# Linear attention with queries projected feature-major: SiLU written twice, partitions swapped by two DMAs a tile

### Which function is being tuned?

```python
def _lrpe(t, theta, offset=0):
    n = t.shape[-2]
    idx = (jnp.arange(n) + offset).reshape(1, -1, 1)
    ang = theta * idx
    return jnp.concatenate([t * jnp.cos(ang), t * jnp.sin(ang)], axis=-1)
q = jax.nn.silu(x @ Wq)
k = jax.nn.silu(x @ Wk)
v = x @ Wv
q, k, v = (split(q), split(k), split(v))      # 16 heads of 16 features
q = _lrpe(q, theta)
k = _lrpe(k, theta)
energy = jnp.einsum('bhnd,bhmd->bhnm', q, k) * mask
out = jnp.einsum('bhnm,bhmd->bhnd', energy, v)
out = out.transpose(0, 2, 1, 3).reshape(b, n, d)
out = out @ Wo
gate = jax.nn.sigmoid(x @ G1 @ G2)
out = out * gate
out = (out - mu) / jnp.sqrt(var + EPS) * gamma + beta
```

### What was edited?

Queries are projected with features on partitions and tokens along the row, from a copy of the query weights whose columns are put in even and odd order. ScalarE writes their SiLU twice, once per table half. Two DMAs per tile swap even and odd partitions between the copies. VectorE multiplies the result by tables that are stored by feature as well, and its product is the transposed query itself. Keys keep their way, with sine and cosine now alternating. The tables by feature are made in the experts' stage: a transpose on VectorE and four DMAs of 128-byte pieces per turn, 16 turns. Gamma and beta load later, as their space holds the transposed table. The query transposes and their copy are gone.

```diff
@@ experts: sync
+                        e.wait_ge(S["cTst"], 16 * SPLIT * TURNS)
                         wide.start(e)
...
+                    for u in turn(h, 8):
+                        e.wait_ge(S["csT"], u + 1)
+                        for a in range(SPLIT):
+                            e.dma_start(by_feature(rows(by_dim, u), a), csT[BLOCK * a:BLOCK * a + BLOCK, :].rearrange(
+                                "j (c r i) -> j c r i", c=4, r=4)).then_inc(S["cTst"], 16)
@@ experts: ScalarE and VectorE
-                e.activation(cs[:], red[:], ACT.Sin).then_inc(S["cs"], 1)
+                    e.wait_ge(S["csT"], u)
+                e.activation(cs[:].rearrange("p (n x) -> p x n", x=2), red[:], ACT.Sin).then_inc(S["cs"], 1)
...
+            for u in turn(h, 9):
+                e.wait_ge(S["cs"], u + 1)
+                if u >= 1:
+                    e.wait_ge(S["cTst"], 16 * SPLIT * u)
+                e.transpose(csT[:], cs[:]).then_inc(S["csT"], 1)
@@ attention_recurrence: sync
+                for i in tile(s, 4, NT):
+                    e.wait_ge(S["qks"], i + 1)
+                    for y in range(2):
+                        e.dma_start(B[i % 2]["q2"][1 - y:P:2, :, y, :],
+                                    B[i % 2]["q2"][y:P:2, :, y, :]).then_inc(S[f"qd{i % 2}"], 16)
...
+                    e.dma_start(CQ[u % 2][:], rows(by_dim, u)).then_inc(S[f"cq{u % 2}"], 16)
@@ attention_recurrence: TensorE
+                    for m in range(KC):
+                        for k in range(KC):
+                            e.matmul(bE[:, 0, m * P:(m + 1) * P],
+                                     wq[:, k, m * P:(m + 1) * P], d["xnT"][:, k, :], start=(k == 0),
+                                     stop=(k == KC - 1))
                     for k in range(KC):
-                        o = e.matmul(bE[:, 0], d["xnT"][:, k, :], wqk[:, k, :], start=(k == 0), stop=(k == KC - 1))
+                        o = e.matmul(bE[:, 0, C:2 * C], d["xnT"][:, k, :], wqk[:, k, C:2 * C], start=(k == 0),
+                                     stop=(k == KC - 1))
...
-                    e.wait_ge(S["qr"], i + 1)
+                    e.wait_ge(S["kr"], i + 1)
...
-                    if i >= 1:
-                        e.wait_ge(S["st"], i)
-                    for c in range(CH):
-                        o = e.transpose(bE[:, 2, c * P:(c + 1) * P], d["qr"][:, c * P:(c + 1) * P], ident)
-                    o.then_inc(S["tq"], 1)
-                    for u in pair(s, 11):
-                        carry_product(e, u)
-                    e.wait_ge(S["kr"], i + 1)
                     if i >= 1:
                         e.wait_ge(S["y"], i)
                     for c in range(CH):
                         o = e.transpose(bE[:, 3, c * P:(c + 1) * P], d["kr"][:, c * P:(c + 1) * P], ident)
                     o.then_inc(S["tk"], 1)
+                    for u in pair(s, 11):
+                        carry_product(e, u)
...
+                    if i >= 1:
+                        e.wait_ge(S["st"], i)
@@ attention_recurrence: VectorE
+        def rotated_queries(e, i):
+            d, u = B[i % 2], i // 2
+            e.wait_ge(S[f"qd{i % 2}"], 32 * (i // 2 + 1))
+            e.wait_ge(S[f"cq{u % 2}"], 16 * (u // 2 + 1))
+            if i >= 2:
+                e.wait_ge(S["O"], i - 1)
+            e.tensor_tensor(d["qT"][:], d["q2"][:].rearrange("p m y n -> p (m y) n"), chunks(CQ[u % 2][:], CH),
+                            ALU.mult).then_inc(S["qT"], 1)
...
                 for i in tile(s, 4, NT):
-                    rotated(e, i, 0, "qr")
-                    rotated(e, i, 1, "kr")
+                    rotated_keys(e, i)
...
                     e.tensor_tensor(d["y"][:], bE[:, 3, 0:C], d["gt"][:], ALU.mult).then_inc(S["y"], 1)
                     e.wait_ge(S["y"], i + 1)
                     norm_stats(e, S, "1", i, d["ln1"], d["y"][:], 2)
+                for i in tile(s, 4, NT):
+                    rotated_queries(e, i)
@@ attention_recurrence: ScalarE
-                e.wait_ge(S["tq"], i + 1)
-                if i >= 2:
-                    e.wait_ge(S["O"], i - 1)
-                e.copy(d["qT"][:], chunks(bE[:, 2], CH)).then_inc(S["qT"], 1)
...
+                    wide.wait(e)
+                    for k in range(KC):
+                        o = e.copy(wq[:, k].rearrange("p (m n y) -> p m n y", m=KC, y=2),
+                                   wqk[:, k, 0:C].rearrange("p (m y n) -> p m n y", m=KC, y=2))
+                    o.then_inc(S["wq"], 1)
...
-                    e.activation(d["qks"][:], chunks(bE[:, 0], 2), ACT.Silu).then_inc(S["qks"], 1)
+                        e.wait_ge(S["qT"], i - 1)
+                    e.activation(d["q2"][:], bc(chunks(bE[:, 0, 0:C], KC), 2, 2), ACT.Silu).then_inc(S["qks"], 1)
+                    e.activation(d["ks"][:], bE[:, 0, C:2 * C], ACT.Silu).then_inc(S["ks"], 1)
```

More of the change, by code:

```diff
@@ L154, in build @@
     yg = dram("yg", [SLOTS * P, C], F32)
-    tables = dram("tables", [T // 2, 2 * C], F32)
+    tables, by_dim = dram("tables", [T // 2, 2 * C], F32), dram("by_dim", [T // 2, 2 * C], F32)
     with ExitStack() as keep:
@@ L203, in then_experts @@
             def then_experts(w2, xa, lead, hb, yb, mb, V):
-                return experts(nc, xn1, yg, w13, lane_w, w2, xa, lead, source, expert, W, stage, tables, K, T, C, KC,
+                return experts(nc, xn1, yg, w13, lane_w, w2, xa, lead, source, expert, W, stage, tables, by_dim, K, T, C, KC,
                                E, PAIRS, ONES, MIXED, F, later, wide, hb, yb, mb, V)
             def then_attention(X):
-                return attention_recurrence(nc, A, W, Sw, xn1T, x1, ysh, yg, weight, place, tables, K, T, C, KC, E * KC * 2 * F,
+                return attention_recurrence(nc, A, W, Sw, xn1T, x1, ysh, yg, weight, place, tables, by_dim, K, T, C, KC, E * KC * 2 * F,
                                             PAIRS + ONES, UNITS, MIXED, later, wide, X)
@@ L1009, in mixed_space, with experts @@
             "gT": chunks(b[:, 0:KF * P], KF), "xa": b[:, KF * P:KF * P + C]}
-def experts(nc, xn1, yg, w13, lane_w, w2, xa, lead, source, expert, W, stage, tables, K, T, C, KC, E, PAIRS, ONES, MIXED, F,
+def experts(nc, xn1, yg, w13, lane_w, w2, xa, lead, source, expert, W, stage, tables, by_dim, K, T, C, KC, E, PAIRS, ONES, MIXED, F,
             later, wide, hb, yb, mb, V):
@@ L1023, in experts @@
     S = semaphores(nc, "ex", "xT h si g y yo yst wa wb"
-                             " pos ang trnq trn hi mid lo ahead red cs cst"
+                             " pos ang trnq trn hi mid lo ahead red cs cst csT cTst"
                              " mpad mxa mxT mst mread mh0 mh1 msi0 msi1 mg0 mg1 mgTp mgTa mgTb my myo myst")
@@ L1043, in experts @@
         pos, ang = sb("pos", [P, TURNS]), sb("ang", [P, C])
-        trn, red, cs = (sb(n, [P, 2, C]) for n in ("trn", "red", "cs"))
+        trn, red = (sb(n, [P, 2, C]) for n in ("trn", "red"))
+        cs, csT = sb("cs", [P, 2 * C]), W["gamma_beta"][:].rearrange("p x c -> p (x c)")
         LEAD = ONES // 2
@@ L1109, in gpsimd, with by_feature @@
                         gather(e, M["xa"], SLOTS + m, S["mxa"])
+        def by_feature(dr, a):
+            return dr.rearrange("(r j) (c b i) -> b j c r i", r=4, c=4, i=BLOCK)[a]
         def sync(e, n0, n1):
@@ L1124, in sync @@
                         e.wait_ge(S["cs"], u + 1)
-                        e.dma_start(rows(tables, u), cs[:].rearrange("p x c -> p (x c)")).then_inc(S["cst"], 16)
+                        e.dma_start(rows(tables, u), cs[:]).then_inc(S["cst"], 16)
+                    for u in turn(h, 8):
[3 more added lines that the diff above has]
+                                "j (c r i) -> j c r i", c=4, r=4)).then_inc(S["cTst"], 16)
             if n1 == JOBS:
                 e.wait_ge(S["cst"], 16 * TURNS)
+                e.wait_ge(S["cTst"], 16 * SPLIT * TURNS)
         own = {}
@@ L1432, in attention_weights @@
         ("wqk", [P, KC, 2 * C]), ("wvg", [P, KC, 2 * C]), ("g2", [P, C]),
[L1433 to L1436, removed]
+        ("gamma_beta", [P, 2, C]), ("theta", [P, C]))}
+    W |= {n: W["gamma_beta"][:, x] for x, n in enumerate(("gamma", "beta"))}
+    return W, [(W["g2"][:], A["G2"]), (W["theta"][:], A["theta"].partition_broadcast(P))], (
+        [(W["wqk"][:], kcn(A["Wqk"])), (W["wvg"][:, :, 0:C], kcn(A["Wv"]))]
+        + [(W[n], A[n].partition_broadcast(P)) for n in ("gamma", "beta")])
 def recurrence_weights(sb, A, C, KC):
@@ L1484, in norm_apply, with attention_recurrence @@
     e.activation(dst, src, ACT.Identity, scale=ln.rs[:, 0:1], bias=ln.nm[:, 0:1]).then_inc(S[f"ap{tag}"], 1)
-def attention_recurrence(nc, A, W, Sw, xn1T, x1, ysh, yg, weight, place, tables, K, T, C, KC, ROOM, JOBS, UNITS, MIXED, later, wide, X):
+def attention_recurrence(nc, A, W, Sw, xn1T, x1, ysh, yg, weight, place, tables, by_dim, K, T, C, KC, ROOM, JOBS, UNITS, MIXED, later, wide, X):
     CH = 4
@@ L1499, in attention_recurrence @@
     out = A["out"]
```

(40 more changed lines are left out.)

### What does the profiler show before the change?

One profiled execution on the slowest core, in us unless ns is written; L12 is line 12 of the kernel. 1 busy time (PEld: TensorE's weight loads), 2 busy tenths in 40 slices (PEclk: granted clock), 3 DMA queues, 4 the chain that ended last, 5 costly groups with the idle time before them and its releaser, 6 DMA issues.

```text
span 1368.3 us, 35590 instructions
## 1 busy us (share of the span) xinstructions
PE 1331.7 (97%) x12448; PEld 1117.9 (82%) x12448; DVE 947.3 (69%) x2351; ACT 672.4 (49%) x1820; POOL 769.8 (56%) x1278
## 2 busy tenths in 40 slices
PE   7999999999999999999999999989999999999996
PEld 6888888777987878787878789877888888888885
DVE  5888888486446665656565543467888888888865
ACT  4666666412533333333333333345566666666654
POOL 3566565315665545454545430746677777777534
PEclk9999999999999999999999999999999999999999
DMA  5444344263111111111111113541111212111000
GB/s 168 123 115 116 111 136 126 66 196 113 50 43 45 44 48 47 40 55 40 47 48 46 40 42 118 164 123 50 52 59 49 59 60 71 49 52 56 10 10 31
DMA packets 112014, 99.81 MB, mean 73 GB/s; under 512 B 17376, under 2 KB 101088, under 8 KB 111840
## 3 DMA queue, kind: packets, MB, share of 16 engines
q1 hardware_dynamic: 98944, 78.92, 18.8%
q0 software_dynamic: 11520, 17.06, 4.8%
q10 hardware_dynamic: 1376, 1.57, 0.3%
HBM read 63.68 MB, written 33.82 MB: 71 GB/s over the span
## 4 chain that ended last, share of the span: by engine, by line
PE 92%; DVE 3%; issue 2%; ACT 1%; POOL 1%; DMA 0%; DVEq 0%; POOLq 0%; ACTq 0%
PE wa_P L1281 11%; PE wa_Y L1293 6%; PE wa_qv L1281 6%; PE wa_Z L1293 5%; PE wa_xk L1281 5%; PE la_E L1783 4%; PE la_G L1656 3%; PE wa_Y L474 3%; PE la_E L1898 2%; PE wa_S L1174 2%; PE wa_xk L525 2%; PE wa_S L461 2%; PE wa_qv L534 2%; PE la_E L1788 2%; PE la_O L1656 2%; PE wa_qv L537 2%
## 5 line engine op out<-in xcount | busy, mean ns | idle before, releaser
L1083 POOL DMA_INDIRECT slot_xa<-xn,source x240 | 241.5, 1006 | 220.2 <-DVE lane_w L1250 99.0
L1281 PE MATMUL wa_P<-ex_xT,lane_w 128*128 128x256 f32 (+1 forms) x476 | 97.9, 358 | 0.1
L1281 PEld LDWEIGHTS wa_P<-ex_xT,lane_w 128*128 128x128 f32 x476 | 81.5, 191 | 12.7 <-issue 3.7
L2260 POOL DMA_INDIRECT la_a<-yg,place x64 | 65.3, 1020 | 37.0 <-issue 14.4
L1471 POOL TENSOR_SCALAR la_ln_ve<-la_ln_mv 128x1 f32<-128x1 f32 x128 | 30.0, 235 | 98.8 <-DVE la_ln_mv L1464 92.4
L1148 ACT COPY lane_w<-w 128x256 f32 x204 | 77.7, 383 | 10.3 <-issue 9.5
L1950 DVE TENSOR_TENSOR la_em<-la_E,consts 128x512 f32<-128x512 f32 x128 | 79.1, 679 | 4.2 <-PE la_E L1898 3.9
L1475 POOL TENSOR_TENSOR la_ln_rs<-la_ln_ve,consts 128x1 f32<-128x1 f32 x128 | 74.1, 579 | 10.7
L1148 DVE COPY lane_w<-w 128x256 f32 x204 | 59.3, 292 | 14.7 <-issue 13.7
L1165 DVE COPY stage<-w 128x768 f32 (+1 forms) x96 | 51.4, 535 | 23.2 <-issue 16.5
L1783 PE MATMUL la_E<-la_wqk,la_xnT 128*128 128x512 f32 x128 | 61.3, 601 | 1.2 <-DVE la_em L1950 0.7
(11 more groups left out here) (364 smaller groups left out, 3875.8 us busy)
## 6 DMA issues: line engine op xcount, KB each, us to landing
w<-in_w SPq DMA_DIRECT2D x32, 320.0 KB, 3.7
yg<-ex_yo SPq DMA_DIRECT2D x26, 256.0 KB
w<-in_w SPq DMA_DIRECT2D x16, 384.0 KB, 4.4
wa_xa<-in_x SPq DMA_DIRECT2D x32, 128.0 KB, 2.1
x<-wa_xo SPq DMA_DIRECT2D x32, 128.0 KB, 1.7
xn<-wa_xn SPq DMA_DIRECT2D x32, 128.0 KB, 1.8
xn1T<-wa_x1T SPq DMA_DIRECT2D x32, 128.0 KB, 2.2
tables<-ex_cs SPq DMA_DIRECT2D x16, 256.0 KB, 2.7
```

Of the source, the lines that this page charges most:

```text
L1083: e.indirect_dma_start(rows_in[:, a * KC * BLOCK:(a + 1) * KC * BLOCK], None, quarters, bass.IndirectOffsetOnAxis(ap=source[:, a, slot:slo ...
L1281: o = e.matmul(hb[m % len(hb)][:, x * w:(x + 1) * w], lanes[:, m % RING, k, x * P:(x + 1) * P], xT[n % 2][:, k, 0:w], start=(k == 0), stop ...
L2260: e.indirect_dma_start(YG[k][i % 4][:], None, yg, bass.IndirectOffsetOnAxis(ap=place[:, k, t:t + 1], axis=0)).then_inc(S[f"a{k}{i % 4}"], 16)
```

### How fast was the old version?

| What | us |
|---|---|
| median of 3 runs | 1374.46 (1373.17 to 1376.29) |
| the profiled execution's own time | 1370.4 |
| its span | 1368.3 |
| PE busy in the span | 1331.7 (97%) |
| PE busy from 1100 to 1200 us | 99.84 |
| PEld busy | 1117.9 (82%) |
| DVE busy | 947.3 (69%) |
| ACT busy | 672.4 (49%) |
| POOL busy | 769.8 (56%) |

### Did it help?

Change in run time: +0.72%.

| What | before | after |
|---|---|---|
| median, us (4 runs each) | 1374.57 | 1384.45 |
| lowest to highest, us | 1373.17 to 1376.29 | 1382.92 to 1386.46 |
| ratio of the times, 95% interval | | 1.0072 (1.0054 to 1.0090) |
| the profiled execution's own time, us | 1370.4 | 1383.72 |
| its span, us | 1368.3 | 1381.9 |

The change makes the kernel 9.9 us slower. The two profiled executions lie 13.3 us apart, as the one of before was faster than the other timed runs of its kernel; so stretches read from the traces add up to more than 9.9 us.

A forecast was written before the change was run, and what follows sets the result against it. TensorE was taken to bound the attention and recurrence stage, delayed by VectorE's order. About 10 us lost over 24 full steps, 2 to 3 gained in the first tiles and 0 to 2 lost in the experts' stage gave 1381 us, range 1364 to 1389.

The forecast's parts named there:

- The main cause: Attention and recurrence stage: VectorE's 0.69 us query product moves behind the gated product, so TensorE's projection starts 0.1 and 0.6 us later.
- the two DMA swaps of a tile: Attention and recurrence stage: the swaps have several microseconds before the query product needs them, so nothing was counted.
- The steady pair of tiles: The 24 full steps: later projection starts and the dearer projection cost 0.8 to 0.9 us a pair, about 10 us.
- The handover from the first mask to the projection: Steady tiles: a first mask of 0.62 us, then a semaphore of about 0.1 us before TensorE's projection.
- The narrower products: Query projection on TensorE: four 128-column products instead of half of a 512-column one, +0.04 us a tile.
- The removed transposes: TensorE, each token tile: four query transposes go, counted as 0.44 us saved.
- The first tiles: Start of the attention and recurrence stage, less VectorE work: gain of 0.4 us each, 2 to 3 us in all.
- The counter-case: VectorE finds slack in front of the mask, TensorE keeps its 0.4 us a tile: 1362 us; chance of faster 0.27.
- The experts' stage: Making the tables adds 16 transposes to a VectorE with idle time, and many small DMA packets: 0 to 2 us.

### Why was the prediction right, and which of its terms were wrong?

The forecast was 1381 us, slower by about 7; measured were 1384.45 us, slower by 9.9 (ratio 1.0072, interval 1.0054 to 1.0090). The mechanism was named, but several terms were off, nearly all to the same side. The terms themselves came to 7 to 10 us, so 1381 took their lower end. Between the two profiled executions the difference is 13.3 us, so the parts below add up to about twice the forecast. The stated range was 25 us wide; that the time fell inside it says less than the steps do.

**The main cause.** VectorE's query product (queries times position tables, 0.69 us) left a gap in which VectorE waited for TensorE, and went into a gapless stretch that ends in the mask for which TensorE's next projection waits. VectorE's idle time ahead of the state update rose from 14.1 to 31.4 us (900 to 1300 us of the traces), and TensorE's waits for VectorE rose from 0.7 to 20.8 us. These are waits for the mask product on the energies and for the bias sum, which adds the recurrence's output bias to its carry product. Three runs bear it out. With the product moved just ahead of the gated product (output times gate, the operation that it had moved behind) and nothing else changed, the ratio fell from 1.0072 to 1.0023. With an extra product of the same size at that place in the kernel before, it was 1.0112. With the swapped halves of the queries left out, so that no swap delays the product, and the rest of the change kept, it was 0.9967 with the product in its old place and 1.0094 with it in the new one. The prediction named this mechanism. It looked for the free time in the wait of 0.86 us ahead of the gated product; most of it showed up earlier, ahead of the state update. Put just ahead of the gated product, the query product delays that one, and TensorE's key transposes waited 5.4 us for it (0.7 us in the changed kernel).

**What forces the place.** The prediction took the late place as a choice of order and counted nothing for the two DMA swaps of a tile. The transfers themselves cost nothing in the steady part: without them, in the changed order, the kernel took 1.0094, no less. But rows show that they keep the product out of its old place. In the kernel with the product just ahead of the gated product, their issue ended at 1092.69 us in a tile whose gap on VectorE ended at 1093.19, and at 1106.87 in the next tile, whose gap ended at 1107.73; the product needs 0.69 us of that. So it is the place of the product that turned a small gain into a loss, by these runs, and the delay of the swaps that forces the place, by these rows; no run kept the swaps and put the product into the gap. The landing of a swap has no row. In the tile named first the product started at 1095.82 us without a wait for it, so it took at most 3.1 us from the end of the issue.

**The steady pair of tiles, mis-sized.** Forecast was 0.8 to 0.9 us more a pair; the trace has 29.2 us instead of 28.1. Every second tile also carries the recurrence's work on the outputs. In the tile without it the projection started 6.58 us after the gated product instead of 6.41, where 0.1 more was forecast. In the other it was 7.36 instead of 6.54, where 0.6 more was forecast. The handover from the first mask to the projection was counted with 0.72 us and takes 0.82 (the mask product alone is 0.68, not a quarter of the merged row). And the product with gamma, which the forecast left as it was, grew from 0.57 to 0.77 us in the tile with the output work, as it began earlier against a GpSimd product. TensorE's wait for the bias sum (10.9 us in 11 waits) is not a cost beside these: with that sum moved earlier, the wait for the mask grew from 9.9 to 17.4 us, and the ratio was 1.0069. The tile did fall from 15.0 to 14.6 us in that run, but the product with gamma took 0.48 us in it instead of 0.77.

**The narrower products, mis-sized.** Forecast was +0.04 us a tile for the query projection in narrower pieces. Both projections together went from 1.72 to 1.83 us in the tile without output work and from 1.80 to 1.83 in the other. The removed transposes took the 0.44 us that were counted, so TensorE's saving is 0.33 us in the first of these tiles, and 0.35 us came of it with the swaps left out and the query product in its old place.

**The first tiles, wrong in sign.** A gain of 2 to 3 us was forecast for them, as VectorE has less work there. The first nine intervals between value projections sum to 126.4 us against 123.0. Three of them grew by 0.66 us each. In the first of these the kernel before had only 0.1 us to spare: the projection started at 915.40 us, 0.92 us after the first mask product at 914.48, where 0.82 is about the least that any tile shows. The kernel before with the extra product shows the same growth in these three (0.6 us each), and the kernel without swaps and with the product in its old place does not, so this is the main cause again. One more, from the second to the third value projection, grew from 15.5 to 16.9 us. No engine's row shows a wait for a swap in it. TensorE stopped for 2.0 us in the middle of a group of products, then its granted clock was 0.50, the lower of its two levels (1.2 GHz), from 894 to 896 us and 0.73 in the 2 us after that; 24 products took 4.31 us, where they took 2.68 with the swaps left out, after a stop of 1.2 us and at a clock of 1.00. The kernel before has such a stop of 2.3 us too, and also kept a clock of 1.00. Why TensorE stops there, and why the clock fell in one trace and not in the others, stays open.

**The counter-case, mispriced.** The other side was priced at 1362 us, with the whole TensorE saving kept. Even with the product back in its gap only 0.33% was gained, about 4.5 us. In the tile with output work VectorE had no time to spare even before: the projection started 0.82 us after the first mask product began, about the least that any tile shows. So it could not follow TensorE, and the product with gamma made VectorE's stretch longer still: that tile took 14.41 us instead of 14.14, while the other fell from 13.94 to 13.59.

**The experts' stage, not refuted.** Up to 2 us were forecast. In the two traces the third stage's first value projection starts 0.7 us earlier than before, but between kernels with the same experts' stage that start varies by 4 us.

**What stays open.** Why the tile with output work is 0.27 us longer than before even with the product in its old place is read from the traces and was not isolated by a run: 0.24 us are the product with gamma (0.81 us there, 0.57 before), and 0.03 the narrower products. The order on GpSimd, which sets that duration, was never changed by itself.

### What carries over to other kernels?

When an operation is taken off a nearly full engine by a detour over DMA, ask first what the detour's delay does to the in-order engine that consumes the data: its product may have to leave a gap that was free and land in a stretch that is not. Measure the stretch from the last wait of the second engine to the result that the full engine waits for, in every kind of tile, and compare what is left with the shortest handover that the trace shows. A tile with nothing left limits the gain even where nothing moves. Two waits of the full engine in a row can be one lateness: removing the first only lengthens the second. And a move in time can lengthen other operations, when they fall differently against a third engine. The gap itself can be read beforehand: it is the idle time in front of the next operation of the old place, with the time that the move sets free.

### What did the runs show of the hardware?

The duration of VectorE's gamma product, one shape throughout, depends on when a GpSimd product begins. It was 0.45 us in the tiles without the work on the outputs, where none ran beside it. Where the GpSimd product began 0.06 us after it, it took 0.45 us; 0.08 us after, 0.48; 0.18 us after, 0.57; 0.39 us after, 0.77; 0.42 us after, 0.81; and where the GpSimd product had begun 0.20 us before it, 1.50 us. These are the steady tiles with the work on the outputs, in the kernels of this document. In the changed kernel, on GpSimd's timeline:

```profile
1127.87 1.30 POOL L2301 DMA_INDIRECT la_a<-yg,place  x1 [0.30 <-issue]
1129.20 1.82 POOL L2315 TENSOR_TENSOR la_h<-la_h,la_xo 128x256 f32<-128x256 f32 x2
```

The gamma product ran from 1128.81 to 1129.58 and the beta product (0.83 us, 0.48 in the other tile) from 1129.61; both read two tensors from SBUF. The Trainium skill, "SBUF — State Buffer", section "SBUF: two separate sides", says that a VectorE operation with two SBUF inputs and a GpSimd operation that reads SBUF exclude each other at a shared pair of ports, whichever starts first. The trace agrees in that these VectorE products are 0.3 to 0.4 us longer there than in the tile where no such GpSimd product runs beside them, and in that the gamma product took longest, 1.50 us, where the GpSimd product had begun first: that one ended at 1099.70 us and the gamma product at 1099.98. By that rule a product that starts first would keep its 0.45 us; the measurements differ there, with 0.57 to 0.81 us where the gamma product had begun first.

A partition swap of 64 KB within SBUF took SyncE about 0.6 us to issue (median 0.604 us of 64). For the two of a tile together the rows show 1.25 to 2.1 us.
